# x for layer 0's products: from its SBUF buffer in place of a PSUM bank

## The edit

Layer 0's products read x from the SBUF tile `xall`, into which the DMA writes it. ScalarE's copy into the PSUM bank goes, with its semaphore and with the two waits ahead of each copy; VectorE waits for the DMA of `xall` instead.

```diff
-        xps = banks[:, 5, :]
...
-            def copy_x(c, s, turn):
-                act.wait_ge(xall_loaded[s], 16 * (turn + 1))
-                if not starts_at_zero(c):
-
-                    act.wait_ge(made["W"], number(0, c - 1, L0_PAIRS - 1) + 1)
-                nc.scalar.copy(xps, xall[s][:, :]).then_inc(xps_ready, 1)
...
                 for g in (0, 1, 3, 4, 5):
                     take_high(1, c, s, g)
-                if not last:
-                    copy_x(c + 1, b, next_turn)
                 take_high(1, c, s, 7)
...
-            copy_x(0, 0, 0)
             square(0, 0, 0)
...
                 nc.vector.tensor_tensor(whole[slot(0, c, s, g)][:, :, :],
-                                        xsh[s % 2][:, g * PAIR:(g + 1) * PAIR, :], twice(xps),
+                                        xsh[s % 2][:, g * PAIR:(g + 1) * PAIR, :],
+                                        twice(xall[s % 2][:, :]),
                                         ALU.mult).then_inc(made["W"], 1)
...
-                    dve.wait_ge(xps_ready, c + 2)
+                    dve.wait_ge(xall_loaded[b], 16 * (next_turn + 1))
                     dve.wait_ge(xsh_loaded[b][0], LOADED * (next_turn + 1))
...
-            dve.wait_ge(xps_ready, 1)
+            dve.wait_ge(xall_loaded[0], 16)
             dve.wait_ge(xsh_loaded[0][0], LOADED)
```

More of the change, by code:

```diff
@@ L263, in dlrm_tower @@
         low_weights = sem("low_weights")
-        xps_ready = sem("xps_ready")
         made = {k: sem(f"made_{k}") for k in "WPD"}
```

## What the kernel has to compute

```python
e = jnp.stack([tbl_0[ids[:, 0]], ..., tbl_31[ids[:, 31]]], axis=1)   # 1024 x 32 fields x 16
x0 = h = e
for i in range(3):
    z = (x0[:, :, None, :] * h[:, None, :, :]).reshape(B, F * G, E)
    y = relu(einsum('oc,bce->boe', W[i], z) + b[i][None, :, None])   # 128 maps
    x_keep, h = (y[:, :64], y[:, 64:]) if i < 2 else (y, y)
    xs.append(x_keep)
h = concatenate([sum(concatenate(xs, 1), axis=2), dense_ctx], axis=1)
h = maximum(h @ W_top1 + b_top1, 0.0)
h = maximum(h @ W_top2 + b_top2, 0.0)
y = h @ W_top3
```

## Where the time went without the edit

| what | value |
|---|---|
| time, median of 3 runs | 960.99 us (960.16 to 961.61) |
| profiled execution | 962.32 us, its span 960.5 us |
| TensorE matmul busy | 919.8 us (96%) |
| VectorE busy | 893.7 us (93%) |
| ScalarE busy | 588.0 us (61%) |
| GpSimd busy | 748.8 us (78%) |
| chain that ended last | TensorE 94% |
| copies of x to PSUM | 32, median 591 ns each |

### One profiled run, no edit

How to read it: one execution, slowest core, us unless ns; L and a number is a source line. 1 busy time by engine, 2 the same in 40 slices (tenths; PEclk the granted TensorE clock), 3 DMA queues, 4 the chain that set the end, 5 groups by cost and what they waited for, 6 DMA issues and landing times.

```text
span 960.5 us, 11971 instructions
## 1 busy us (share of the span) xinstructions
PE 919.8 (96%) x3152; PEld 593.6 (62%) x3152; DVE 893.7 (93%) x824; ACT 588.0 (61%) x708; POOL 748.8 (78%) x516
## 2 busy tenths in 40 slices
PE   0589999999999999999999999999999999999999
PEld 0256666666666666666666666666666666666665
DVE  1579999999999999999999999999999999999981
ACT  1356666666665666666666666666666666656644
POOL 6588888888888888888898888888888888875510
PEclk9899999999999999999999999999999999999999
DMA  4864345445544553455445435544454355344000
GB/s 144 318 207 175 130 179 189 149 152 194 194 141 153 185 192 138 161 193 177 146 160 188 170 137 186 193 172 131 179 188 159 141 194 194 131 163 182 1 0 1
DMA packets 44702, 153.37 MB, mean 160 GB/s; under 512 B 10023, under 2 KB 23079, under 8 KB 28296
## 3 DMA queue, kind: packets, MB, share of 16 engines
q1 hardware_dynamic: 34760, 148.30, 41.2%
q0 software_dynamic: 8192, 2.11, 2.8%
q10 hardware_dynamic: 1728, 2.69, 0.8%
HBM read 148.87 MB, written 4.20 MB: 159 GB/s over the span
## 4 chain that ended last, share of the span: by engine, by line
PE 94%; POOL 2%; DMA 1%; issue 1%; DVE 1%; ACT 0%; SPq 0%; DVEq 0%; POOLq 0%
PE banks L820 78%; PE banks L830 11%; POOL gathered L393 1%; PE banks L898 1%; PE banks L844 1%; POOL plow L404 1%; DMA xsh<-x_scratch 1%; PE banks L836 1%; PE banks L906 0%; PE banks L846 0%; DMA gathered<-in_tables,rows_now 0%; DVE pfull L684 0%; DMA x_scratch<-gathered 0%; ACT banks L493 0%; DVE whole L700 0%
## 5 line engine op out<-in xcount | busy, mean ns | idle before, releaser
L404 POOL TENSOR_TENSOR plow<-pfull,phigh 128x1024 fp32r<-128x1024 f32 x192 | 456.3, 2393 | 104.5 <-ACT phigh L516 103.6
L820 PE MATMUL banks<-whole,w_whole 128*128 128x512 f32 x640 | 297.2, 595 | 5.0 <-DVE whole L684 5.0
L393 POOL DMA_INDIRECT gathered<-in_tables,rows_now x256 | 246.6, 963 | 65.2 <-issue 56.2
L516 ACT CAST phigh<-pfull 128x1024 fp32r<-128x1024 f32 x192 | 201.2, 1048 | 96.8 <-DVE pfull L684 95.2
L516 ACT CAST dhigh<-banks 128x1024 fp32r<-128x1024 f32 x160 | 162.3, 1015 | 143.0 <-DVE banks L684 142.0
L684 DVE TENSOR_TENSOR pfull<-xsh,banks 128x1024 f32<-128x1024 f32 x192 | 232.3, 1210 | 7.0 <-ACT banks L493 7.0
L684 DVE TENSOR_TENSOR banks<-xsh,banks 128x1024 f32<-128x1024 f32 x160 | 195.8, 1224 | 11.9 <-ACT banks L493 10.7
L693 DVE TENSOR_TENSOR dlow<-banks,dhigh 128x1024 fp32r<-128x1024 f32 x160 | 194.3, 1214 | 0.0
L684 DVE TENSOR_TENSOR whole<-xsh,banks 128x1024 f32<-128x1024 f32 x160 | 193.6, 1210 | 0.0
L820 PE MATMUL banks<-phigh,w_high 128*128 128x512 f32 x384 | 191.1, 498 | 1.3 <-POOL plow L404 1.3
L820 PEld LDWEIGHTS banks<-whole,w_whole 128*128 128x128 f32 x640 | 121.3, 190 | 109.6 <-issue 98.2
(11 more groups left out here) (57 smaller groups left out, 602.5 us busy)
## 6 DMA issues: line engine op xcount, KB each, us to landing
xsh<-x_scratch SPq DMA_DIRECT2D x128, 1024.0 KB, 6.2
xall<-x_scratch SPq DMA_DIRECT2D x32, 256.0 KB, 3.0
gathered<-in_tables,rows_now POOLq DMA_INDIRECT x256, 3.1
x_scratch<-gathered SPq DMA_DIRECT2D x128, 32.0 KB, 1.5
wt_sb<-in_wt SPq DMA_DIRECT2D x2, 512.0 KB
pfull<-in_w_split ACTq DMA_DIRECT2D x1, 768.0 KB, 4.6
pfull<-in_w_split ACTq DMA_DIRECT2D x1, 640.0 KB, 5.7
w_whole<-in_w_whole ACTq DMA_DIRECT2D x1, 384.0 KB, 6.5
```

Source lines behind the costliest of these rows:

```text
L393: pool.indirect_dma_start(out=gathered[s][:, n * EMBED:(n + 1) * EMBED], out_offset=None, in_=tables, in_offset=bass.IndirectOffsetOnAxis( ...
L404: nc.gpsimd.tensor_tensor(plow[k][:, :, :], pfull[:, k, :, :], phigh[k][:, :, :], ALU.subtract).then_inc(low["P"], 1)
L516: nc.scalar.copy((phigh if kind == "P" else dhigh)[k][:, :, :], full).then_inc(high[kind], 1)
L820: last = nc.tensor.matmul(y, w, z, start=start and m == 0, stop=stop and m == len(terms) - 1)
```

## On the chip

Change in run time: +4.3%.

The kernel takes 1002.23 us (median of 4 runs, 1001.37 to 1002.46) against 961.18 us before (median of 4 runs, those of the table above and one more): 4.3% slower, ratio 1.0429 (95% interval 1.0412 to 1.0445), or 41.05 us.

What follows compares the result with a forecast made beforehand. TensorE, busy for all 828.00 us from 88 to 916, was taken to set the pace. Nothing from ScalarE, nothing on VectorE and 0 to 3 us in all from GpSimd gave 961.5 us, range 959.8 to 972.

Steps and rivals of the forecast that it cites:

- GpSimd pays: Layer 0's products: GpSimd's gather and subtraction each held up to about 1.1 us; after idle time 0 to 0.1 us per chunk.
- nothing on VectorE: Term of the sum: VectorE loses no time per chunk, its product with two SBUF operands staying at 1.21 us.
- The gather beside the first product: GpSimd gather beside layer 0's first product in each chunk: held by up to about 1.1 us.
- The only case that the prediction had of this kind: Kernel start: gather issued 0.27 us into an all-SBUF VectorE subtraction took 2.31 us; VectorE kept its rate.
- The prediction's rival: First product waits behind a gather: 0.6 less 0.2 us slack, 31 chunks, 12 us, about 973; slower by over 0.2%: 0.40.
- The copy of 0.59 us: ScalarE's copy per chunk: removing it returns nothing, as nothing on the pace-setting path waits for it.
- no slower by itself: Layer 0's product with two SBUF operands: length stays 1.21 us, from the rate of all-SBUF subtractions at the start.
- The slack of about 0.2 us: VectorE runs about 0.2 us per chunk behind its own limit; its one wait is 0.18 us, after layer 0's products.

## Review

### Why the prediction was wrong

It forecast 961.5 us and at most 972, and the kernel took 1002.23.

**The main cause.** VectorE and GpSimd hold each other up when VectorE reads both operands from SBUF, and in the second of each chunk's two layer 0 products it is VectorE that waits: 2.95 us in place of 1.21, until GpSimd's subtraction for the squares is ending. VectorE had about 0.27 us of slack per chunk; the remaining 1.46 us lengthen the chunk from 27.60 to 29.06 us and make VectorE, no longer TensorE, the engine that sets the pace. With that product moved 1.7 us earlier and nothing else changed, the kernel took 962.2 us; with the subtraction moved three gathers later instead, 966.8 us.

**The step that failed: GpSimd pays.** The prediction read in the profile of before that the subtraction starts at 524.20, inside the second product (523.77 to 524.98), and concluded that the product would hold the subtraction by up to 1.1 us, which GpSimd's 1.93 us of idle time absorbs. The meeting was rightly seen; its loser was not, and the term "nothing on VectorE" measured 1.46 us per chunk in 28 of the 32 chunks, 40.7 of the 41.05 us. With GpSimd's 0.2 us copy of row numbers, which stands between the gather and the subtraction, moved away, the product began 0.45 us ahead of the subtraction (515.02 against 515.47) and waited for its end all the same, 2.82 us long. The gather beside the first product, the other hold that was priced at up to 1.1 us, was held by 0.17 us (1.11 in place of 0.94). The only case that the prediction had of this kind was a gather at the start of the kernel, held inside a VectorE subtraction with two SBUF operands while VectorE kept its rate. A gather does wait for such a product (1.79 us in place of 0.94); the GpSimd subtraction queued behind a running gather did not, and VectorE did. One kind of instruction was taken as the measure of another.

**The prediction's rival was near, and too small.** It had VectorE wait, but behind a gather, at the first product, 0.6 us: 973 us. In the changed kernel the first product began 0.35 us into a gather and took 1.22 us: that gather in flight didn't hold VectorE. The rival should have been priced at the second product with the whole rest of the subtraction: 523.77 to 525.46, the end of the subtraction in the profile before, is 1.7 us, less 0.2 of slack, over 28 to 31 chunks 42 to 47 us. All its numbers could be read in the profile before.

**What held.** The copy of 0.59 us returned nothing: with the operand in SBUF and the copy kept, the kernel took 1001.73 us, without it 1002.23. A product with two SBUF operands is no slower by itself: 1.22 us where nothing meets it. The slack of about 0.2 us was right (0.27 by the difference of 1.73 and 1.46).

The Trainium skill, SBUF — State Buffer, section Who interferes with whom, states that a VectorE instruction with two SBUF inputs contends with a GpSimd instruction that reads SBUF, and that one with at most one, outside the modes that use two ports, does not; the traces agree (2.95 against 1.21 us at the same place in the order). The same section has the order of issue decide who waits. By the starts in the trace the product began ahead of the subtraction and lost, so a start in the trace can't be taken for that order; the measurement decides.

### What to carry to other kernels

An operand of VectorE that lies in PSUM while the other is in SBUF may keep VectorE clear of GpSimd, and the copy that puts it there can be worth far more than it costs: here 0.59 us of a ScalarE with time to spare against 1.46 us on the pace-setting path. Before a second SBUF operand is brought in, list what GpSimd runs beside that instruction, price the case in which VectorE waits for the end of each GpSimd elementwise instruction that overlaps it, and compare with VectorE's slack. If they meet, a change of order (here one product 1.7 us earlier) can take the cost away.

### What was not expected of the hardware

- Which engine waited did not follow the starts in the trace. Begun 0.51 us into a gather, layer 0's second product was held for 1.73 us where GpSimd's row copy and the subtraction for the squares stood behind that gather, and not at all where the row copy was followed by another gather; then the row copy waited, 0.84 us in place of 0.20. What decides it stays open.
- VectorE was not let in between two GpSimd subtractions in a row. In the first chunk of the changed kernel layer 0's pair of products began inside them (VectorE, then GpSimd) and took 4.92 us in place of 2.34; here it cost nothing further on, as a wait for `h2` followed, which shrank from 5.39 to 2.50 us.

```profile
48.66 4.92 DVE L688 TENSOR_TENSOR whole<-xsh,xall 128x1024 f32<-128x1024 f32 x2
56.08 1.23 DVE L672 TENSOR_TENSOR banks<-xsh,banks 128x1024 f32<-128x1024 f32 x1 [2.50 <-ACT banks L491]
```

```profile
46.60 4.75 POOL L402 TENSOR_TENSOR plow<-pfull,phigh 128x1024 fp32r<-128x1024 f32 x2
51.51 1.77 POOL L391 DMA_INDIRECT gathered<-in_tables,rows_now  x1 [0.16 <-issue]
```

- A gather that begins inside such a product is longer by about the time that is left until VectorE's next instruction starts: 1.79 us with 0.86 us left (546.75 to 547.61), 1.11 us with 0.21 us left (542.81 to 543.02), 0.94 us in the clear.
